# Long convolution with low-rank and dense mixing on eight cores: 64-row convolution of two channels at once, and a regrouped last stage

## The chip, the cores and the metric

The kernel runs on the 8 cores of one Trainium2 chip. Each core has 16 of the 128 samples and does the whole computation on them; the cores don't exchange anything. The metric is the device time of the slowest core in microseconds (us). TensorE is the matrix engine, VectorE (DVE), ScalarE (ACT) and GpSimd (POOL) are the elementwise engines, and SyncE (SP) issues most of the transfers.

## The reference

`x` is (128 samples, 64 channels, 1024 steps), float32. Four layers follow one another, each added to `x`:

```python
# layer 0: a causal convolution with a kernel built from parameters, masked by a length per sample
P = dtA[:, :, None] * arange(1024)                      # dtA: (64 channels, 64 modes), complex
K = 2.0 * einsum('hn,hnl->hl', Cs, exp(P)).real         # (64 channels, 1024 lags)
u_m = u * mask[:, None, :]
y = (causal convolution of u_m with K, by FFT) + u_m * D[:, None]
x = x + y * mask[:, None, :]
# layers 1 and 2: low-rank adapters of rank 16, picked per sample (8 and 64 adapters)
x = x + einsum('bnr,bor->bno', einsum('bni,bri->bnr', x, B[ids]), A[ids])
# layer 3: a 64 x 64 channel mix and a bias, picked per sample (32 of them)
x = x + einsum('bct,bcd->bdt', x, w[subjects]) + bias
```

## The kernel before

**Number format.** Nearly every product is made of float16 halves: a value v is split into high = fp16(v) and low = fp16(v - high), and a product is high*high + high*low + low*high. ScalarE makes the high part by a copy, VectorE or GpSimd the low part by a subtraction.

**Filter tables.** The filter K is made for four groups of channels (`GROUPS`: 0 to 7, 8 to 23, 24 to 43, 44 to 63). For each group GpSimd multiplies out angles (L341, L342) and decay arguments (L336, L337), VectorE reduces the angles to turns (`turns`, L620), ScalarE takes sines and exponentials (`trig`, `decay`), GpSimd weighs them (`weigh`, L344), VectorE multiplies them together (`tables`, L640; its last instruction is L656), and TensorE sums over the modes (`kernel_products`, L811, the small float32 matmuls of L819 with 32 stationary columns in four column blocks of the array). ScalarE and VectorE split the result (L454, L660), and it goes to a table `k_rows` in HBM (`store_k`). Groups 0 and 1 are made ahead of the loop, 2 and 3 inside it.

**Convolution.** Step t is written as block j = t // 128 and row t % 128. For channel h, SyncE loads a table `toep` (L310) in which partition r holds the filter shifted by r, high and low interleaved. The load fills only 64 partitions; VectorE copies it, shifted by 64 steps, into the other 64 (`copy_rows`, L681, L687). Even channels are loaded to the lower 64 partitions, odd ones to the upper (`upper`). `convolve` (L827) then has for each lag of a block (8 lags) three matmuls with 128 rows: stationary is the table's 128 x 128 piece, moving the reversed x (`xh`, `xl`) of (8 - lag) blocks by 16 samples, so 128, 112, ..., 16 columns. Four channels share a PSUM bank (a chunk; 16 chunks). `keep` (L707) then writes the result over x in `xt` where the mask allows, ScalarE makes `x1h` (L480) and VectorE `x1l` (L712).

**Order of work.** Each engine's program is written out by hand; the instructions wait on semaphores only. VectorE's loop goes over the 16 chunks: the copy of the next chunk's first channel, keep(n), the three other copies of the next chunk, low_x1(n-1), then what else is due at that chunk. Between the channels TensorE turns the gathered adapter tables around (`turn_b` L852 with 128 moving columns, `turn_a` L860 with 64, both float32) after the channels in `TURN_B` and `TURN_A`, and multiplies A by B of the two adapter layers after those in `JOIN` (`join` L873), so that layer 2 can be applied to x1 alone. x loads, x_back loads and gathers are issued by GpSimd from a like loop over chunks.

**Last stage.** For each of 8 pairs of samples TensorE does, in this order: the product of z with the mix matrix (`ps_q`, L921), `turn_back` of the next pair (L897, 16 matmuls: x1 back to channel-major), the product `ps_m` (L925), `down` of the next pair (L909, 24 matmuls of 64 columns: x1 times B), and then ten matmuls of 512 columns: six for the channel mix of both samples with a block-diagonal 128 x 128 matrix (L939) and four for the adapters (L943, L944). ScalarE and VectorE between them evacuate: `qf` (L532), `xnh` (L527), `qh` (L538) and the lower output half (L542) on ScalarE; `ql` (L800), `xnl` (L786), `zf` (L792) and the upper output half (L807) on VectorE. The output of a pair is stored by SyncE.

## Time and profile before

| | |
|---|---|
| median of 3 runs | 226.17 us (225.24 to 227.77) |
| the profiled execution | 225.69 us |
| its span on the slowest core (core 6) | 223.9 us (221.1 to 223.9 on the 8 cores) |
| around the span | 1.8 us |
| busy: TensorE, VectorE, ScalarE, GpSimd | 134.8, 169.0, 70.7, 72.1 us |
| mean granted clock of TensorE | 0.873 to 0.892 of full speed |
| moved by transfers | 36.31 MB, 162 GB/s over the span |

The span runs from the first to the last instruction on the core that took longest. A busy matmul count contains overlap, since matmuls are pipelined: the distance between the starts of two matmuls tells what one costs, not its own duration. The granted clock is 1 at 2.4 GHz and 0.5 at 1.2 GHz.

How the rows further down are read: a row of busy time by stretch has the stretch, its length, then busy us and count of instructions for TensorE's matmuls, its weight loads, VectorE, ScalarE and GpSimd, then the mean granted clock, the busy share of the DMA engines and GB/s. A group has line, engine, operation, output<-inputs, shapes and count, then busy us and mean ns of one, then the engine's idle time before it. Chain and timeline rows have start, duration, then what ran; x16 means that sixteen records are merged, and a float32 matmul leaves two records.

### The profile page before, as it was taken

How to read it: one execution, taken by the hardware profiler on the slowest of the kernel's cores; microseconds unless marked ns; L12 is line 12 of the kernel's file. 1: busy time of each engine (PE TensorE's matmuls, PEld its weight loads, DVE VectorE, ACT ScalarE, POOL GpSimd, SP SyncE). 2: the span in 40 equal slices, each digit the busy share in tenths (PEclk: the TensorE clock that was granted, in tenths of full speed). 3: DMA queues.
4: the chain of work that ended last, by engine and by line, in shares of the span. 5: the costliest groups of instructions: out<-in, count | busy, mean ns of one | idle time of the engine just before them, and what ended most of it. 6: DMA issues, size and time to landing. Idle time of an engine off the chain costs nothing.

```text
span 223.9 us, 5425 instructions; the slowest of 8 cores (221.1 to 223.9 us)
## 1 busy us (share of the span) xinstructions
PE 134.8 (60%) x2352; PEld 117.3 (52%) x2352; DVE 169.0 (75%) x275; ACT 70.7 (32%) x106; POOL 72.1 (32%) x65
## 2 busy tenths in 40 slices
PE   0000100631486519948694996857967399999982
PEld 0000000631486519948694996747966386556640
DVE  1899796999939993999499799699899824554441
ACT  2135053006401831254322224213331134334441
POOL 1578794665681096050063053080000000000000
PEclk9999999995558555996999599997999859999998
DMA  4996149725798635999999999997530001222233
GB/s 106 247 341 154 40 163 217 179 32 149 204 259 205 161 100 121 264 236 236 227 191 273 276 188 257 228 235 177 161 95 3 0 3 74 113 97 94 98 136 145
DMA packets 14010, 36.31 MB, mean 162 GB/s; under 512 B 5346, under 2 KB 5538, under 8 KB 13986
## 3 DMA queue, kind: packets, MB, share of 16 engines
q1 hardware_dynamic: 8850, 25.49, 44.6%
q0 software_dynamic: 2992, 10.23, 16.7%
q10 hardware_dynamic: 2144, 0.25, 0.9%
q8 instruction: 18, 0.29, 0.6%
q14 instruction: 6, 0.05, 0.1%
HBM read 31.47 MB, written 4.49 MB: 161 GB/s over the span
## 4 chain that ended last, share of the span: by engine, by line
DVE 51%; PE 30%; issue 8%; ACT 4%; POOL 2%; DMA 1%; ACTq 1%; SPq 0%; DVEq 0%
DVE toep L687 16%; PE ps L841 8%; DVE a_hl L728 5%; PE ps L939 5%; DVE xt L707 4%; PE ps L897 4%; PE ps L860 3%; PE ps L909 3%; DVE x1l L712 3%; DVE k_rounded L627 3%; DVE k_cu L650 2%; PE ps L944 2%; PE ps L925 2%; PE ps L943 2%; DVE work L574 1%
## 5 line engine op out<-in xcount | busy, mean ns | idle before, releaser
L841 PE MATMUL ps<-xh,toep 128*128 128x128 f16 (+7 forms) x1024 | 72.7, 211 | 28.0 <-DVE toep L687 25.2
L841 PEld LDWEIGHTS ps<-xh,toep 128*128 128x128 f16 x1024 | 68.3, 108 | 29.9 <-issue 15.2
L841 PE MATMUL ps<-xl,toep 128*128 128x128 f16 (+7 forms) x512 | 69.5, 211 | 0.1
L687 DVE COPY toep<-toep 64x2048 f16<-64x2048 f16 x64 | 52.5, 820 | 1.9
L841 PEld LDWEIGHTS ps<-xl,toep 128*128 128x128 f16 x512 | 51.8, 108 | 0.2 <-issue 0.2
L819 PE MATMUL ps<-k_v,k_u 128*32 128x32 f32 x128 | 2.6, 243 | 49.2 <-DVE k_v L656 49.2
L819 PEld LDWEIGHTS ps<-k_v,k_u 128*32 128x32 f32 x128 | 2.1, 153 | 49.4 <-issue 26.9
L480 ACT ACTIVATE x1h<-xt 128x512 f16<-128x512 f32 x16 | 10.0, 628 | 42.3 <-DVE xt L707 42.2
L707 DVE COPY_PREDICATED xt<-mask,ps 128x512 f32<-128x512 uint8 x16 | 11.8, 738 | 14.4 <-PE ps L841 14.1
L351 POOL TENSOR_TENSOR xl<-x_back,xh 128x1024 f16<-128x1024 f32 x8 | 17.2, 2145 | 1.2 <-ACT xh L432 1.1
L370 POOL DMA_DIRECT2D xt<-in_x x5 | 3.0, 608 | 42.0 <-DVE x1l L712 42.0
L728 DVE SCALAR_TENSOR_TENSOR a_hl<-work,a_hl 64x1024 f16<-64x1024 f32 x8 | 14.5, 1818 | 0.2
L712 DVE TENSOR_TENSOR x1l<-xt,x1h 128x512 f16<-128x512 f32 x16 | 12.0, 751 | 0.6
L800 DVE TENSOR_TENSOR ql<-ps,qh 64x128 f16<-64x128 f32 x8 | 2.3, 289 | 13.4 <-ACT qh L538 13.4
L786 DVE TENSOR_TENSOR toep<-ps,toep 128x1024 f16<-128x1024 f32 x8 | 9.7, 1215 | 2.6 <-ACT toep L527 2.5
L542 ACT ACTIVATE toep<-ps,wn 128x512 f32<-128x512 f32 x8 | 5.5, 687 | 17.4 <-PE ps L944 17.4
L527 ACT ACTIVATE toep<-ps 128x1024 f16<-128x1024 f32 x8 | 8.2, 1023 | 8.4 <-PE ps L897 8.4
L860 PE MATMUL ps<-const,work 128*128 128x64 f32 x64 | 9.2, 304 | 2.4 <-DVE btl L717 2.4
L432 ACT ACTIVATE xh<-x_back 128x1024 f16<-128x1024 f32 x8 | 8.4, 1046 | 7.2 <-DMA x_back<-in_x_back 6.1
L807 DVE TENSOR_SCALAR toep<-ps,wn 128x512 f32<-128x512 f32 x8 | 6.0, 750 | 5.6 <-PE ps L944 5.6
L860 PEld LDWEIGHTS ps<-const,work 128*128 128x128 f32 x64 | 8.7, 219 | 2.6 <-issue 2.6
L346 POOL TENSOR_TENSOR k_su<-k_su,par 128x640 f32<-128x640 f32 (+1 forms) x3 | 4.3, 1438 | 17.7 <-ACT k_cu L437 17.7
(134 smaller groups left out, 313.6 us busy)
## 6 DMA issues: line engine op xcount, KB each, us to landing
toep<-k_rows SPq DMA_DIRECT2D x64, 272.0 KB, 6.9
out<-toep SPq DMA_DIRECT2D x8, 512.0 KB, 2.7
x_back<-in_x_back POOLq DMA_DIRECT2D x6, 512.0 KB, 9.5
xt<-in_x POOLq DMA_DIRECT2D x5, 512.0 KB, 8.2
xt<-in_x SPq DMA_DIRECT2D x3, 512.0 KB, 9.7
x_back<-in_x_back SPq DMA_DIRECT2D x2, 512.0 KB, 6.8
const<-in_consts SPq DMA_DIRECT2D x1, 288.0 KB
mix<-in_consts SPq DMA_DIRECT2D x1, 256.0 KB
```

Source lines behind the costliest of these rows:

```text
L351: GP.tensor_tensor(m.xl[:, n % XHS, :, :], m.x_back[:, n % XBS, :, :], m.xh[:, n % XHS, :, :], ALU.subtract).then_inc(xl_ready, 1)
L432: S.activation(m.xh[:, n % XHS, :, :], m.x_back[:, n % XBS, :, :], ACT.Copy).then_inc(xh_ready, 1)
L480: S.activation(by_time(m.x1h, n), x_chunk(n), ACT.Copy).then_inc(x1h_ready, 1)
L687: V.tensor_copy(to, of).then_inc(table_copied, 1)
L707: V.copy_predicated(x_chunk(n), m.mask[:].rearrange("p j b h -> p (j b) h"), conv_bank(n).rearrange("p (h t) -> p t h", h=BANK_CH)).then_i ...
L712: V.tensor_tensor(by_time(m.x1l, n), x_chunk(n), by_time(m.x1h, n), ALU.subtract).then_inc(x1l_ready, 1)
L728: V.scalar_tensor_tensor(m.a_hl[others, p, :], m.a_s[rows, p // 2 % 2, :], A_SCALE, m.a_hl[rows, p, :], ALU.mult, ALU.subtract).then_inc(a ...
L786: V.tensor_tensor(m.xnl[:, p % 2, :], turned(p), m.xnh[:, p % 2, :], ALU.subtract).then_inc(xnl_ready, 1)
L841: last = PE.matmul(to[:, d * B:JB], m.toep[:, h % TS, cols, part], xs[:, slot, h % XC, 0:JB - d * B], start=(d == 0 and part == 0 and xs i ...
L860: last = PE.matmul(turned_a[:, j, :, :], m.a_s[:, k % 2, j * P:(j + 1) * P], const(m, "ident_a").rearrange("p (b l r) -> p b l r", b=4, l= ...
L897: last = PE.matmul(turned(p)[:, j * P:(j + 1) * P], xs[:, j, 2 * p:2 * p + 2, :].rearrange("p b h -> p (b h)"), m.ident[:], start=start, s ...
L939: PE.matmul(ps[:, 4 + half, :], w[:, p, :], xs[:, p % 2, cut], start=(i == 0), stop=False)
```

## The change

Convolution:
- A table slot now holds two channels, `channels(q)` = (low, low + 4), the one's in partitions 0 to 63 and the other's in 64 to 127, each filled by the load. The copies on VectorE, `upper` and `copy_rows` are gone. There are 8 slots instead of 10, with two channels each.
- `convolve(q)` handles both channels: 16 lags of 64 steps, three parts, two sides, so 96 matmuls of 64 rows by 128 stationary columns. The sides alternate and write to different banks; four banks are used instead of three (0, 1, 2, 7). The widths are again 128 down to 16, each for two lags.
- x_back comes from the host reordered to half blocks. `x_back` and `xh`, `xl` keep their sizes.
- The loops of VectorE, ScalarE and GpSimd go over 8 groups of 8 channels instead of 16 chunks; the turns and joins come after the pair of their channel. VectorE has turns(2) ahead of the mask, and tables(2) and turns(3), tables(3) at other places. The kernel products of groups 2 and 3 follow pairs 3 and 7 instead of channels 5 and 13.

Last stage:
- `x1h` and `x1l` lie side by side in one tile (`x1`), `bth` and `btl` in `bt`. A matmul now takes one sample's high and low x1 as its 128 stationary columns. `turn_back` makes 16 matmuls without accumulation, with high in rows 0 to 63 and low in 64 to 127, kept as float16 by ScalarE for the first sample (`keep_first`) and by VectorE for the second (`keep_second`). `down` makes 16 matmuls (64 columns) for high and low against high and low.
- The ten matmuls of 512 columns become fourteen: four of 128 x 64, two sets of four of 64 x 64 (`low_terms`, the second after a wait for the first), and two full ones.
- z is copied and not scaled; q is scaled on VectorE (`scale_q`) where ScalarE copied it. The next q product stands at the end of the round, `down` ahead of `turn_back`.
- `mix` has 128 rows (8 small copies per quad instead of 4), `iw` is made by 4 additions instead of 2 and needs no clearing; `a_hl` holds the high rows always in partitions 64 to 127, for which ScalarE makes 12 copies instead of 8.

The core of the diff:

```diff
-TS = 10
+TS = 8
 HALF = P // 2
 TW = L + HALF
-K_AT = (None, None, 1, 3)
-K_AFTER = (None, None, 5, 13)
+LAGS = L // HALF
 XHS = 3
-CONV_BANKS = 3
+CONV_BANKS = (0, 1, 2, 7)
...
+def channels(q):
+
+    low = q // BANK_CH * XC + q % BANK_CH
+    return low, low + BANK_CH
+
+
+def first_pair(g):
+
+    return min(q for q in range(H // 2) if max(channels(q)) >= GROUPS[g][0])
...
+SPLIT_A = (1, 1, 2, 2, 4, 4, 5, 6)
+GATHER_B, GATHER_A = (2, 3), (3, 4)
+K_AFTER = (None, None, 3, 7)
+IW_AT = 3
...
-                def load_toeplitz(h):
-
-                    if h >= TS:
-                        sp.wait_ge(conv_done, h - TS + 1)
-                    rows = loaded_rows(h)
-                    sp.dma_start(m.toep[rows, h % TS, :, :].rearrange("p t s -> p (t s)"),
-                                 bass.AP(m.k_rows.tensor, (h * KPAD + 1) * 2, [[2, HALF], [1, 2 * TW]])
-                                 ).then_inc(toep_loaded[h % TS], 16)
+                def load_toeplitz(q):
+
+                    if q >= TS:
+                        sp.wait_ge(conv_done, q - TS + 1)
+                    low, high = channels(q)
+                    sp.dma_start(m.toep[:, q % TS, :, :].rearrange("p t s -> p (t s)"),
+                                 bass.AP(m.k_rows.tensor, (low * KPAD + 1) * 2, [[(high - low) * KPAD * 2, 2], [2, HALF], [1, 2 * TW]])
+                                 ).then_inc(toep_loaded[q % TS], 16)
...
-                for n in range(CHUNKS - 1):
-                    if n % 2 and n // 2 + XS < XCHUNKS:
-                        load_x(n // 2 + XS)
-                    if n % 2 == 0 and n and n // 2 + 2 < XCHUNKS:
-                        low_x(n // 2 + 2)
-                        if n // 2 + 2 + XBS < XCHUNKS:
-                            load_x_back(n // 2 + 2 + XBS)
+                for n in range(XCHUNKS):
+                    if n and n + 2 < XCHUNKS:
+                        low_x(n + 2)
+                        if n + 2 + XBS < XCHUNKS:
+                            load_x_back(n + 2 + XBS)
...
+                    if n + XS < XCHUNKS:
+                        load_x(n + XS)
...
+                for n in range(XCHUNKS):
+                    if n and n + 2 < XCHUNKS:
+                        high_x(n + 2)
+                    for h in of_group(n):
+                        for jobs, do in ((TURN_B, high_b), (TURN_A, high_at)):
+                            if h in jobs:
+                                do(jobs.index(h))
+                    if n < 2:
+                        high_k(n + 2)
+                        store_k(act, n + 2, range(E))
+                    high_x1(2 * n)
+                    high_x1(2 * n + 1)
+                    if n == 0:
+                        decay(3)
+                        trig(3)
...
-                def copy_rows(h):
-
-                    dve.wait_ge(toep_loaded[h % TS], 16 * (h // TS + 1))
-                    low = m.toep[0:HALF, h % TS, HALF:TW, :].rearrange("p t s -> p (t s)")
-                    high = m.toep[HALF:P, h % TS, 0:L, :].rearrange("p t s -> p (t s)")
-                    to, of = (low, high) if upper(h) else (high, low)
-                    V.tensor_copy(to, of).then_inc(table_copied, 1)
...
-                for h in range(0, BANK_CH):
-                    copy_rows(h)
                 low_k(1)
+                turns(2)
                 make_mask()
-                turns(2)
-                for n in range(CHUNKS):
-                    following = range(BANK_CH * (n + 1), BANK_CH * (n + 2)) if n + 1 < CHUNKS else ()
-                    for h in following[:1]:
-                        copy_rows(h)
-                    keep(n)
-                    for h in following[1:]:
-                        copy_rows(h)
-                    if n:
-                        low_x1(n - 1)
-                    for k in beside(TURN_B, n):
-                        low_b(k)
-                    for k in beside(TURN_A, n):
-                        low_at(k)
-                    for k in beside(JOIN, n):
-                        if k == 0:
-                            dve.wait_ge(mix_loaded, 16)
-                        keep_mix(k)
-                    for g in range(2, len(GROUPS)):
-                        if n == K_TABLES[g]:
-                            tables(g)
-                        if n == K_AT[g]:
-                            low_k(g)
-                            if g + 1 < len(GROUPS):
-                                turns(g + 1)
+                tables(2)
+                for n in range(XCHUNKS):
+                    for h in of_group(n):
+                        for jobs, do in ((TURN_B, low_b), (TURN_A, low_at), (JOIN, keep_mix)):
+                            if h in jobs:
+                                do(jobs.index(h))
+                    keep(2 * n)
+                    keep(2 * n + 1)
+                    if n < 2:
+                        low_k(n + 2)
+                    low_x1(2 * n)
+                    low_x1(2 * n + 1)
+                    if n == 0:
+                        turns(3)
+                        tables(3)
...
+                def keep_second(p):
+                    dve.wait_ge(turned_back, p + 1)
+                    if p >= 2:
+                        dve.wait_ge(mixed_done, p - 1)
+                    V.tensor_copy(m.xn[:, p % 2, 1, :], turned(1)).then_inc(xn1_ready, 1)
+
+                def keep_z(p):
                     dve.wait_ge(z_done, p + 1)
                     if p:
                         dve.wait_ge(q_done, p)
+                    V.tensor_copy(m.zf[:], ps_z).then_inc(zf_ready, 1)
+
+                def scale_q(p):
+                    dve.wait_ge(q_done, p + 1)
+                    V.tensor_tensor(m.qf[:], ps_q, const(m, "q_scale"), ALU.mult).then_inc(qf_ready, 1)
+
+                keep_z(0)
+                keep_second(0)
                 for p in range(PAIRS):
+                    scale_q(p)
                     dve.wait_ge(qh_ready, p + 1)
+                    V.tensor_tensor(m.ql[HALF:P], ps_m[HALF:P], m.qh[HALF:P], ALU.subtract).then_inc(ql_ready, 1)
                     if p + 1 < PAIRS:
+                        keep_z(p + 1)
+                        keep_second(p + 1)
...
-                def convolve(h):
-
-                    if h % XC == 0:
-                        pe.wait_ge(xl_ready, h // XC + 1)
-                    n = h // BANK_CH
-                    if h % BANK_CH == 0 and n >= CONV_BANKS:
-                        pe.wait_ge(x1_ready, n - CONV_BANKS + 1)
-                    pe.wait_ge(table_copied, h + 1)
-                    base = HALF if upper(h) else 0
-                    to = conv_bank(n)[:, (h % BANK_CH) * JB:(h % BANK_CH + 1) * JB]
-                    slot = h // XC % XHS
-                    for d in range(J):
-                        cols = slice(base + P * d, base + P * (d + 1))
+                def convolve(q):
+
+                    group, i = q // BANK_CH, q % BANK_CH
+                    if i == 0:
+                        pe.wait_ge(xl_ready, group + 1)
+                        if group >= 2:
+                            pe.wait_ge(x1_ready, 2 * (group - 1))
+                    pe.wait_ge(toep_loaded[q % TS], 16 * (q // TS + 1))
+                    slot = group % XHS
+                    for d in range(LAGS):
+
+                        first = d // 2
+                        cols = slice(HALF * d, HALF * d + P)
+                        of = slice((1 - d % 2) * JB, (2 - d % 2) * JB - first * B)
                         for part, xs in ((0, m.xh), (0, m.xl), (1, m.xh)):
-                            last = PE.matmul(to[:, d * B:JB], m.toep[:, h % TS, cols, part], xs[:, slot, h % XC, 0:JB - d * B],
-                                             start=(d == 0 and part == 0 and xs is m.xh), stop=(d == J - 1 and part == 1))
+                            for side in range(2):
+                                rows = slice(HALF * side, HALF * (side + 1))
+                                to = conv_bank(2 * group + side)[:, i * JB + first * B:(i + 1) * JB]
+                                last = PE.matmul(to, m.toep[rows, q % TS, cols, part], xs[rows, slot, i, of],
+                                                 start=(d == 0 and part == 0 and xs is m.xh), stop=(d == LAGS - 1 and part == 1))
...
+                    for b in range(2):
+                        for j in range(J):
+                            last = PE.matmul(turned(b)[:, j * P:(j + 1) * P], m.x1[:, j, 2 * p + b, :, :].rearrange("p s h -> p (s h)"),
+                                             m.ident[:], start=True, stop=True)
...
+                mix_q(0)
                 for p in range(PAIRS):
-                    pe.wait_ge(zf_ready, p + 1)
-                    if p:
-                        pe.wait_ge(ql_ready, p)
-                    PE.matmul(ps_q, m.zf[:], m.iw[:, p, :], start=True, stop=True).then_inc(q_done, 1)
                     if p + 1 < PAIRS:
-                        turn_back(p + 1)
+                        down(p + 1)
                     pe.wait_ge(qf_ready, p + 1)
                     PE.matmul(ps_m, m.mix[:, p, :, :].rearrange("k c n -> k (c n)"), m.qf[:], start=True, stop=True).then_inc(m_done, 1)
                     if p + 1 < PAIRS:
-                        down(p + 1)
-                    pe.wait_ge(xnh_ready, p + 1)
-                    pe.wait_ge(xnl_ready, p + 1)
+                        turn_back(p + 1)
                     if p == 0:
                         pe.wait_ge(k_low, len(GROUPS))
                         pe.wait_ge(al_ready, PAIRS)
                     else:
                         pe.wait_ge(out_low, p)
                         pe.wait_ge(out_high, p)
+                    pe.wait_ge(qh_ready, p + 1)
+                    pe.wait_ge(xn0_ready, p + 1)
+                    pe.wait_ge(xn1_ready, p + 1)
+                    cuts = [slice(512 * half, 512 * (half + 1)) for half in range(2)]
+                    own = [slice(H * b, H * (b + 1)) for b in range(2)]
                     for half in range(2):
-                        cut = slice(512 * half, 512 * (half + 1))
-                        for i, (w, xs) in enumerate(((m.iwh, m.xnh), (m.iwh, m.xnl), (m.iwl, m.xnh))):
-                            PE.matmul(ps[:, 4 + half, :], w[:, p, :], xs[:, p % 2, cut], start=(i == 0), stop=False)
+                        for b in range(2):
+                            PE.matmul(ps[own[b], 4 + half, :], m.iwh[:, 2 * p + b, :], m.xn[:, p % 2, b, cuts[half]],
+                                      start=True, stop=False, skip_group_check=True)
                     pe.wait_ge(ql_ready, p + 1)
+
+                    def low_terms(half, stop):
+                        for b in range(2):
+                            PE.matmul(ps[own[b], 4 + half, :], m.iwl[:, 2 * p + b, :], m.xn[0:H, p % 2, b, cuts[half]],
+                                      start=False, stop=stop, skip_group_check=True)
+                            last = PE.matmul(ps[own[b], 5 - half, :], m.ql[HALF:P, own[b]], m.a_hl[HALF:P, p, cuts[1 - half]],
+                                             start=False, stop=stop, skip_group_check=True)
+                        return last
+
+                    low_terms(0, False).then_inc(first_lows_added, 1)
                     for half in range(2):
-                        cut = slice(512 * half, 512 * (half + 1))
-                        PE.matmul(ps[:, 4 + half, :], m.qh[:], m.a_hl[:, p, cut], start=False, stop=False)
-                        last = PE.matmul(ps[:, 4 + half, :], m.ql[:, p % 2, :], m.a_hl[:, p, cut], start=False, stop=True)
+                        PE.matmul(ps[:, 4 + half, :], m.qh[:], m.a_hl[:, p, cuts[half]], start=False, stop=False, skip_group_check=True)
+                    pe.wait_ge(first_lows_added, p + 1)
+                    last = low_terms(1, True)
                     last.then_inc(mixed_done, 1)
+                    if p + 1 < PAIRS:
+                        mix_q(p + 1)
```

## Rows read from the trace of the kernel before

**Rows 1.** Busy us (and instructions) of each engine by stretch.

```profile
84.00:178.50 94.50, 72.10 (x1472) 70.29 (x1472) 80.62 (x110) 27.43 (x35) 22.29 (x18) 0.90 0.79 188
178.50:224.00 45.50, 40.63 (x432) 26.04 (x432) 18.88 (x32) 16.38 (x32) 0.00 (x0) 0.91 0.23 93
```

**Rows 2.** VectorE's groups from 84 to 178.5 us: busy us, mean ns of one.

```profile
L687 DVE COPY toep<-toep 64x2048 f16<-64x2048 f16 x48 | 36.0, 750 | 1.4
```

**Rows 3.** Waits: who waited for whom, us in total, times, longest.

```profile
PE ps L841 <- DVE toep L687: 25.2, 16, 7.4
```

**Rows 4.** The page, rates of transfer in 40 slices.

```profile
GB/s 106 247 341 154 40 163 217 179 32 149 204 259 205 161 100 121 264 236 236 227 191 273 276 188 257 228 235 177 161 95 3 0 3 74 113 97 94 98 136 145
```

**Rows 5.** Chain that ended last, from 176 us: start us, us.

```profile
176.35 0.74 DVE xt L707
...
197.08 0.36 PE ps L921 x2
197.44 1.00 PE ps L897 x16
198.44 0.42 PE ps L925 x2
198.86 0.81 PE ps L909 x24
199.66 1.29 PE ps L939 x6
...
201.82 0.36 PE ps L921 x2
```

**Rows 6.** TensorE's timeline of one channel, full clock: start, duration.

```profile
152.39 0.22 PE L841 MATMUL ps<-xh,toep 128*128 128x128 f16 x1 [3.34 <-DVE toep L687]
...
152.60 0.21 PE L841 MATMUL ps<-xl,toep 128*128 128x112 f16 x1
...
152.75 0.21 PE L841 MATMUL ps<-xl,toep 128*128 128x96 f16 x1
...
152.87 0.20 PE L841 MATMUL ps<-xl,toep 128*128 128x80 f16 x1
...
152.97 0.19 PE L841 MATMUL ps<-xl,toep 128*128 128x64 f16 x1
...
153.25 0.19 PE L873 MATMUL ps<-bth,ath 128*128 128x64 f16 x1
```

**Rows 7.** The same chain, from 80 to 110 us.

```profile
84.94 3.07 PE ps L841 x48
...
105.63 1.96 PE ps L860 x16
```

**Rows 8.** TensorE's timeline, the filter's products, half clock.

```profile
62.60 0.76 PE L819 MATMUL ps<-k_v,k_u 128*32 128x32 f32 x40 [4.05 <-DVE k_v L656]
63.29 0.29 PE L823 MATMUL ps<-d_in,const 1*32 1x5 f32 x8
```

**Rows 9.** Timeline, 41 to 84 us, of VectorE and ScalarE.

```profile
41.05 5.70 DVE L687 COPY toep<-toep 64x2048 f16<-64x2048 f16 x4
...
56.95 1.04 ACT L432 ACTIVATE xh<-x_back 128x1024 f16<-128x1024 f32 x1
...
76.82 3.08 DVE L687 COPY toep<-toep 64x2048 f16<-64x2048 f16 x3
...
83.09 0.82 DVE L656 TENSOR_TENSOR k_v<-k_tv,k_ev 128x640 f32<-128x640 f32 x1
```

**Rows 10.** The page, transfers: KB each, median us to landing.

```profile
toep<-k_rows SPq DMA_DIRECT2D x64, 272.0 KB, 6.9
```

**Rows 11.** The page, VectorE's groups of the last stage.

```profile
L800 DVE TENSOR_TENSOR ql<-ps,qh 64x128 f16<-64x128 f32 x8 | 2.3, 289 | 13.4 <-ACT qh L538 13.4
L786 DVE TENSOR_TENSOR toep<-ps,toep 128x1024 f16<-128x1024 f32 x8 | 9.7, 1215 | 2.6 <-ACT toep L527 2.5
...
L807 DVE TENSOR_SCALAR toep<-ps,wn 128x512 f32<-128x512 f32 x8 | 6.0, 750 | 5.6 <-PE ps L944 5.6
```

222 lines of the change are left out of this document (96 added, 126 removed).

## The prediction

> **What bounds the kernel now.** I read the busy table by stretches first. Three stretches matter: the build-up until the last filter tables are made (to 84 us), the convolution (84 to 178.5 us) and the last stage (178.5 us to the end) [rows 1]. In the convolution VectorE is busy 80.6 of 94.5 us, TensorE's matmuls count 72.1 us although they are pipelined and overlap, and the granted clock averages 0.90. The reader should see that VectorE is the full engine there. The group list of the same stretch says with what: 48 table copies, 36.0 us [rows 2]; the wait list says that TensorE stood 25.2 us for such copies [rows 3]. The page's line of transfer rates shows slices of 228 to 276 GB/s in the convolution, so transfers stand close behind [rows 4]. In the last stage it is the other way round: the chain of waits is TensorE alone, one round of a sample pair being 0.36 + 1.00 + 0.42 + 0.81 + 1.29 + 0.86 (four matmuls of 512 columns, 201.82 less 199.66 less 1.29) = 4.74 us from 197.08 to 201.82 [rows 5].
>
> **Cost of a channel on TensorE, before.** At the full clock (2.4 GHz) one channel's 24 matmuls start between 152.39 and 153.25: 0.86 us. In program order (three matmuls to a width, 128 columns down to 16) the rows' starts give: the first four 0.21 us, 52 ns each; the next three 0.15, 50 each; then 0.12, 40 each; 0.10, 33 each; and the last eleven 0.28, 25 ns each, however narrow [rows 6]. At half the clock (1.2 GHz) two channels take 3.07 us [rows 7].
>
> **The same after the change.** A pair of channels has 96 matmuls (16 lags, 3 parts, 2 sides) of 64 rows instead of 48 of 128; each width comes 12 times. The array works on both row halves if the two sides overlap. No row shows row halves side by side, so bounds from both sides:
> - complete overlap: the pair costs two channels of before, 1.72 us;
> - no overlap: 4 x 0.86 = 3.44 us;
> - overlap limited by the start of each matmul. The nearest row with neighbours in different parts of the array is the filter's products (32 columns, at half the clock): 40 starts in 63.29 - 62.60 = 0.69 us, 17 ns each [rows 8]. At 17 ns a start, two matmuls side by side take at least 35 ns: 0.21 + 0.15 + 0.12 + 14 x 0.035 = 0.97, twice (each width has two lags now) 1.94 us. At the 25 ns of rows 6 they take at least 50: 0.21 + 20 x 0.05 = 1.21, twice 2.42 us.
>
> I take 2.2 us, between these last two: rows 8 is the only one with tiles, but its weights are a quarter as wide.
>
> A rule that speaks against the change is in the Trainium skill, "TensorEngine Tiling (Array Packing)", Instruction Overhead: a matmul pays about 60 cycles however few its columns, so one should not tile a dimension that is already small. By it (an estimate, 25 ns at 2.4 GHz) the pair costs 2.42 us, 5 us more over the stage than my value. The trace agrees where a single tile works (25 ns) and not for neighbouring tiles (17 ns).
>
> **Build-up.** The four copies from 41.05 to 46.75 us go (1.4 us each instead of the mean 0.75 of rows 2; GpSimd works beside them). The low part of group 1's filter and the turns of group 2 stood behind them on VectorE; the copies among and ahead of group 2's tables go too. I count 7.6 us: tables of group 2 near 55 instead of 62.6 us. How much of this reaches the tables of group 3, which ended at 83.91 (83.09 + 0.82)? Against: the chain to them passes through GpSimd's angles, queued behind the low part of the third x chunk, and ScalarE's split of that chunk stays at 56.95, since its load is issued at the same place; this passes on only about 2 us. For: the later part of the chain (turns, sines, weighing, tables) lost time to copies on VectorE as well, three of them 3.08 us at 76.82 [rows 9]. Bounds 2 and 10 us; I take 7: they end near 77. That is nearest to the copies' own sum (5.70 + 3.08 less what the chain hid). TensorE has 8 pairs (16 channels) done by then and stands there; before, 14 channels were done at 84.9. The kernel products take 0.9 us, so 24 pairs are left from 78 us.
>
> **Convolution.** After 78 us: 24 x 2.2 = 52.8 us; the table turns in between, 4 b turns and 4 a turns near 1.96 us and 4 joins of 24 matmuls near 0.81 us at the full clock: 18.9 us [rows 5, 7]; about 3 us for some pairs at half the clock after the wait (a pair at half the clock costs 3.07 if its sides overlap); and the tail, 2.8 us: from 176.35 to 178.5 before [rows 5, 1], and one keep more. Sum 77.5 us: the last stage starts at 155.5 instead of 178.5. Hidden: VectorE without copies has 80.6 - 36.0 = 44.6 us, and 16 more small mix copies and two identities add 4 us, so 49 of 77 us; its waits in program order always have two groups of PSUM ahead of them. ScalarE (27.4 us) gets 4 more a_hl halves, 4 us. Transfers: 16 pairs of tables of 2 x 272 KB [rows 10], three x chunks and two reversed ones of 512 KB, four gathers of as much, 13.6 MB; at 245 GB/s, the middle of rows 4, 56 us: hidden, but close. The eight slots hold 16 channels, deeper than ten slots before.
>
> Moved at no cost: the mask now stands behind the turns of group 2, where VectorE waits for GpSimd anyway. GpSimd drops two clears, and issues each x chunk's load at the end of its group, three groups ahead of use; queued behind its gathers' waits it comes later by some us, with about 12 us of TensorE work still ahead. If that cover were gone, a keep would wait for a 512 KB load, 8 to 10 us once. Sync issues 32 table loads instead of 64, each with the rows of two channels: as many bytes, half the issues. Each waits for both channels' filter groups, which costs only at the first pair of a group (pairs 4, 12, 20), each loaded long before its turn except pair 4, whose group is stored near 46 us (estimate) and used after pair 3. PSUM: the fourth bank of x1 lets two groups of pairs be open; its wait is for keeps two groups back.
>
> **Last stage.** Per pair of samples TensorE has: 16 down matmuls of 64 columns instead of 24 (two thirds of 0.81, 0.54), the small product (0.42), 16 turns (1.00 by its row, 0.88 by starts a little over the 52 ns of 128 columns), four 128 x 64 matmuls of 512 columns side by side two by two (0.43), two sets of four 64 x 64 (0.22 each), two full ones (0.43), and the next q product (0.36): 3.5 us, plus a hole. The hole: the scaling of q moves from ScalarE to VectorE, behind its 0.75 us output copy. The q product is read from 0.4 us on, the output copy runs from 0.1 to 0.85 and the scaling to 1.15 us; TensorE is done with down at 0.8 and waits 0.35. VectorE per round: 1.22 + 0.75 and three small ones at 0.29 = 2.8 us, so it is not the bound [rows 11]. Period 3.85 us, 0.89 less than 4.74, times 8 = 7.1 us. Without overlap of the column tiles and quarters: 1.7 us more, 5.55 us. Rows 8 speak for overlap: 40 matmuls at 17 ns each where two passes of 32 columns at 1.2 GHz alone take 53 ns.
>
> **Sum.** Span: 223.9 - 23.0 - 7.1 = 193.8 us. The profiled execution's own time was 225.69, 1.8 above its span: 195.6. The median of three runs, 226.17, is 0.5 above that. Forecast 196 us.
>
> **Rivals.**
> 1. Transfers take the lead. With complete overlap (1.72 us) TensorE would need 66 us after 78, and the loads 56 to 60 us: the stage ends no earlier than 78 + 60 + 5 = 143 us, total 143 + 38.4 + 1.8 = 183. For it: slices at 276 GB/s already; against: eight slots ahead. Chance 0.08.
> 2. The row halves don't overlap, or TensorE is granted half the clock all along: 24 x 3.44 + 18.9 + 5.8 = 107 us from 78: 185, last stage 45.5 - 7.1 = 38.4, total 225: no change. At half the clock a pair costs 3.07 and the turns more, with nearly the same sum. For it: no row shows row halves at work, and rows 7 show half the clock after TensorE's wait for tables; against: it waits little once VectorE is free. Chance 0.09.
> 3. Slower: tiles of the array are served one after the other, in rows and columns alike. Then the pair costs 3.44 and the last stage's period 5.55: 185 + 38.4 + 13.6 + 1.8 = 239 us. It decides from 2.9 us a pair on, since the last stage then loses 0.81 x 8 = 6.5 us: (178.5 - 6.5 - 78 - 24.7) / 24. Against: rows 8. Chance 0.10.
> 4. The start of a matmul costs 25 ns in any tile, 2.42 us a pair and thus 5 us more, and the build-up gains only 2 us, 5 more: 206 us. For it: rows 6; against: rows 8. By the Trainium skill's rule above the pair costs what it does here. Chance 0.20.
> Forecast, 189 to 202 us: 0.53.
>
> **The numbers.** Faster by over 1%: 0.53 + 0.08 + 0.20 = 0.81; within 1% (about what a measurement of this kernel can tell from no change): 0.09; slower: 0.10. The range leaves out the cases at 225 and 239: 183 to 216 us, the upper part for a stage partly at half the clock.
>
> **What would show each step.** VectorE near 120 us busy over the span and no copies; the third set of tables ending near 77 us; convolution pairs starting 1.9 to 2.4 us apart at the full clock; no wait of TensorE for VectorE over 1 us between 78 and 150; output copies 3.85 us apart. Wrong if pairs are 3 us apart or more at the full clock, if TensorE waits for tables' loads, or if the output copies are over 4.7 us apart.

## The result, and time and profile after

The changed kernel takes 455.91 us (median of four runs, 454.65 to 456.96) where the kernel before took 226.97 in the same session: the ratio is 2.017, its 95% interval 2.008 to 2.026. Forecast were 196 us and a range of 183 to 216. The time is double, and not one of the four rivals gives it. In some executions the cores of one die take longer at a lower granted clock; medians here are over all runs of a kernel, ratios over the runs without it.

The page of the changed kernel (busy times, tenths in 40 slices, rates, queues, chain by line, transfers):

```profile
PE 166.9 (37%) x3856; PEld 150.0 (33%) x3856; DVE 119.6 (26%) x237; ACT 75.8 (17%) x102; POOL 67.8 (15%) x63
...
PE   0000222322232152225343525342534223337995
...
DMA  7931421114113221221132131211111111100233
GB/s 178 267 96 51 129 92 54 55 56 130 54 54 97 90 91 52 92 92 54 54 124 99 54 90 54 92 53 54 52 53 54 54 54 54 52 36 3 103 131 138
...
q8 instruction: 30, 0.49, 0.4%
...
DMA toep<-k_rows 69%; SPq L311 13%; PE ps L891 2%; DVE toep L795 1%; PE ps L946 1%; PE ps L940 1%; PE ps L954 1%; PE ps L924 1%; DMA k_rows<-khl 1%; DMA const<-in_consts 1%; DVE work L573 1%; PE ps L833 1%; DVE work L611 1%; DVE qf L781 0%; DVE x L704 0%
...
toep<-k_rows SPq DMA_DIRECT2D x32, 544.0 KB
```

The reader is to see that no engine is busy: TensorE 37%, VectorE 26%, and the DMA engines stand at one to three tenths through the whole convolution. In half of the convolution's slices the rates sit at 51 to 56 GB/s and in the others they reach 130 at the most, where the kernel before moved up to 276 in its convolution [rows 4]. So little is moved because the way is narrow, not because it is full. VectorE's 119.6 us are the "near 120" of the forecast. 82% of the chain that ended last are table loads and SP's queue with them.

Its waits (who waited for whom, us in total, times, longest), where [rows 3] had 25.2 us for copies:

```profile
PE ps L833 <- DMA toep<-k_rows: 229.4, 31, 11.6
```

One stretch of 50 us (columns as in [rows 1]), and the one line of SP that issues the loads (duration ns: least, median, most):

```profile
360.00:410.00 50.00, 15.85 (x476) 15.46 (x478) 5.35 (x13) 2.29 (x3) 0.00 (x0) 0.57 0.12 48
```

```profile
L311 SPq DMA_DIRECT2D toep<-k_rows x32: 555/10502/15672, 32.6 to 371.2; - x32
```

A share of 0.12 of 16 engines is two engines. SP's queue is held 10.5 us by each load, 32 times: 336 us. In the 10.5 us one load brings 544 KB, 53 GB/s. TensorE does a pair in some 3 us and waits up to 11.6 us for the next. The end of the convolution and two output copies, in the chain that ended last:

```profile
407.46 3.15 PE ps L833 x96
...
421.57 0.75 DVE toep L795
...
425.78 0.75 DVE toep L795
```

A round of the last stage is 425.78 - 421.57 = 4.21 us; before it was 4.74 [rows 5], and 3.85 were forecast. TensorE's timeline of that round (start, duration; idle before):

```profile
421.77 0.63 PE L903 MATMUL ps<-bt,x 128*128 128x64 f16 x16
...
422.58 0.49 PE L924 MATMUL ps<-qf,mix 128*128 128x128 f32 x2 [0.17 <-DVE qf L781]
422.90 1.06 PE L891 MATMUL ps<-ident,x 128*128 128x128 f16 x16
...
423.89 0.62 PE L940 MATMUL ps<-toep,iwh 128*64 128x512 f16 x4
...
424.44 0.40 PE L946 MATMUL ps<-toep,iwl 64*64 64x512 f16 x1
...
424.78 0.61 PE L954 MATMUL ps<-a_hl,qh 128*128 128x512 f16 x2
...
425.32 0.40 PE L946 MATMUL ps<-toep,iwl 64*64 64x512 f16 x1
...
425.66 0.49 PE L912 MATMUL ps<-iw,zf 128*128 128x128 f32 x2
```

The tiles do overlap: four matmuls of 512 columns in half the array's columns take 424.44 - 423.89 = 0.55 us, four in its quarters 0.34. The hole for the scaling of q is 0.17 us, half of what was forecast.

So two questions: why a load holds two engines, and whether the rest of the forecast would have held without that.

### The profile page after: what moved, and what is told of

The parts are those of the page before. It is cut to its first block, busy times and chain, and to the rows that moved or that the text cites. A ratio compares the mean times of both kernels' runs of the same rounds, so it can differ in the third digit from the quotient of the medians.

```text
span 454.7 us, 8363 instructions; the slowest of 8 cores (452.0 to 454.7 us)
## 1 busy us (share of the span) xinstructions
PE 166.9 (37%) x3856; PEld 150.0 (33%) x3856; DVE 119.6 (26%) x237; ACT 75.8 (17%) x102; POOL 67.8 (15%) x63
## 3 DMA queue, kind: packets, MB, share of 16 engines
q1 hardware_dynamic: 8914, 25.78, 15.4%
## 4 chain that ended last, share of the span: by engine, by line
DMA 71%; SPq 13%; PE 7%; DVE 7%; issue 1%; ACT 0%; DVEq 0%
DMA toep<-k_rows 69%; SPq L311 13%; PE ps L891 2%; DVE toep L795 1%; PE ps L946 1%; PE ps L940 1%; PE ps L954 1%; PE ps L924 1%; DMA k_rows<-khl 1%; DMA const<-in_consts 1%; DVE work L573 1%; PE ps L833 1%; DVE work L611 1%; DVE qf L781 0%; DVE x L704 0%
## 5 line engine op out<-in xcount | busy, mean ns | idle before, releaser
L833 PE MATMUL ps<-xh,toep 64*128 64x128 f16 (+7 forms) x2048 | 100.1, 245 | 238.1 <-DMA toep<-k_rows 229.4
L833 PEld LDWEIGHTS ps<-xh,toep 64*128 64x128 f16 x2048 | 92.0, 127 | 241.7 <-DMA toep<-k_rows 189.5
L833 PE MATMUL ps<-xl,toep 64*128 64x128 f16 (+7 forms) x1024 | 96.7, 244 | 0.0
L833 PEld LDWEIGHTS ps<-xl,toep 64*128 64x128 f16 x1024 | 67.1, 128 | 0.0
L709 DVE TENSOR_TENSOR bt<-ps,bt 128x1024 f16<-128x1024 f32 x4 | 4.9, 1224 | 85.8 <-ACT bt L462 85.8
L482 ACT ACTIVATE x<-xt 128x512 f16<-128x512 f32 x16 | 9.7, 628 | 89.8 <-DVE xt L699 85.1
L844 PE MATMUL ps<-const,b_s 128*128 128x128 f32 x64 | 12.4, 371 | 0.0
L704 DVE TENSOR_TENSOR x<-xt,x 128x512 f16<-128x512 f32 x16 | 10.4, 691 | 5.7 <-ACT x L482 5.2
L844 PEld LDWEIGHTS ps<-const,b_s 128*128 128x128 f32 x64 | 11.6, 281 | 0.1
L720 DVE SCALAR_TENSOR_TENSOR a_hl<-work,a_hl 64x1024 f16<-64x1024 f32 x8 | 9.7, 1218 | 6.3 <-ACT a_hl L478 5.8
```

The costliest lines, as they stand in the source:

```text
L482: S.activation(by_time(m.x1h, n), x_chunk(n), ACT.Copy).then_inc(x1h_ready, 1)
L704: V.tensor_tensor(by_time(m.x1l, n), x_chunk(n), by_time(m.x1h, n), ALU.subtract).then_inc(x1l_ready, 1)
L709: V.tensor_tensor(m.btl[:, :, own, :], turned_table.rearrange("p j (b r) -> p j b r", b=4), m.bth[:, :, own, :], ALU.subtract).then_inc(bt ...
L720: V.scalar_tensor_tensor(m.a_hl[0:HALF, p, :], m.a_s[own, p // 2 % 2, :], A_SCALE, m.a_hl[own, p, :], ALU.mult, ALU.subtract).then_inc(al_ ...
L833: last = PE.matmul(to, m.toep[rows, q % TS, cols, part], xs[rows, slot, i, of], start=(d == 0 and part == 0 and xs is m.xh), stop=(d == LA ...
L844: last = PE.matmul(turned_table[:, j, :], m.b_s[:, k % 2, j * P:(j + 1) * P], const(m, "ident_b"), start=True, stop=True)
```

## The experiments

Theory E: an engine count. The load of a pair has an access pattern of [channel 2][row 64][bytes], 2 outermost, and by this theory a load is dealt out by this first count: two engines. Rival B: two channels in one load, its double size or its 128 partitions, is what is slow. Rival M: the 64-row matmuls or their waits are slow, and the loads only follow. Beside them stands the question whether the forecast holds once the load is mended.

**One load for each channel.** The changed kernel, with this edit alone:

```diff
-  sp.dma_start(m.toep[:, q % TS, :, :]..., bass.AP(..., [[(high - low) * KPAD * 2, 2], [2, HALF], [1, 2 * TW]])
+  for side, h in enumerate((low, high)):
+      sp.dma_start(m.toep[HALF * side:HALF * (side + 1), q % TS, :, :]..., bass.AP(..., [[2, HALF], [1, 2 * TW]])
-  pe.wait_ge(toep_loaded[q % TS], 16 * (q // TS + 1))
+  pe.wait_ge(toep_loaded[q % TS], 32 * (q // TS + 1))
```

> The changed kernel with each pair's table loaded by two transfers of one channel (64 rows outermost in the source) instead of one whose source has the 2 channels outermost. Theory E (the outermost count of 2 puts a load on two of the 16 DMA engines; the changed kernel shows a DMA share of 0.12 while it only loads tables, and 10.5 us for 544 KB): the loads use all engines again, TensorE's waits for tables go, and the rest of the prediction is tested: 190 to 205 us, a pair of channels 1.9 to 2.5 us apart at the full clock. Rival M (the 64-row matmuls or their waits are slow, the loads only follow): still over 350 us. Rival B (reading two channels interleaved is slow in HBM whatever the pattern's order): about 200 us too; the next kernels tell it from E.

Measured 234.85 us (five runs, 233.29 to 235.36) beside 226.93 for the kernel before. 221 of the 229 us lost are back, so rival M falls: the matmuls are the same. The time is above the 190 to 205 us expected. Its page:

```profile
PE 139.4 (60%) x3856; PEld 122.1 (52%) x3856; DVE 121.7 (52%) x237; ACT 75.8 (33%) x102; POOL 68.2 (29%) x63
...
DMA  5998249669999599979987997697500000224223
...
q8 instruction: 30, 0.49, 1.0%
```

The transfers are full again, and no wait of TensorE for tables is left. But 234.85 is not 196: there is a second miss behind the first. Its waits show it, and the chain that ended last shows where:

```profile
PE ps L834 <- issue: 37.1, 17, 5.4
```

```profile
62.67 4.01 issue
66.67 4.25 PE ps L834 x110
70.92 3.87 issue
74.79 3.92 PE ps L834 x91
...
80.08 0.69 PE ps L808 x40
...
83.44 5.36 issue
...
162.74 1.82 PE ps L834 x96
```

TensorE stands in the middle of pairs, with all operands there, for nothing that a semaphore explains ("issue"). The chain lists 110 and 91 matmuls after the first two pauses; the busy table counts 128, and as many weight loads, from each pause to the next:

```profile
66.50:74.50 8.00, 4.25 (x128) 4.11 (x128) 4.60 (x7) 3.24 (x4) 6.24 (x6) 0.71 0.94 232
74.50:79.40 4.90, 3.93 (x128) 3.81 (x128) 0.00 (x0) 0.00 (x0) 1.64 (x2) 0.50 0.67 224
...
88.50:95.50 7.00, 3.68 (x128) 3.59 (x128) 1.91 (x2) 1.58 (x2) 2.80 (x2) 0.50 1.07 237
```

The queue list says what comes in such pauses. Transfers of instructions from 62.67 to 66.67 us (count, MB, share):

```profile
q8 instruction: 1, 0.02, 1.4%
```

There is one such transfer in this pause, one in that of 70.92, one in that of 83.44, and none in the 4.25 us of work between the first two. There are 30 in the kernel, 18 in the kernel before. The changed kernel has 3856 matmuls and 3856 weight loads instead of twice 2352: 3008 instructions in 12 more blocks of 16 KB, about 250 to a block. That fits the 256 instructions (128 matmuls and their weight loads) that lie between two pauses. The times of the blocks fit as well: all 13 such pauses over 1 us from 59 to 189 us end 1.3 to 1.7 us after a block has landed, the first three at 66.67, 74.78 and 79.61 us behind blocks that landed at 65.26, 73.41 and 78.12 us. Theory F, new here: the convolution now runs through its instructions faster than their blocks come in beside full transfers.

Two tries to steer the engine count, [HALF // 2, 4] ahead of [2, HALF // 4] in the kernel above and [HALF, 2] ahead of [2, HALF // 2] in the kernel before, tell nothing: in both the blocks follow one another without a gap and are together the same pattern as without them, and SP's line of the loads stays at 0.60 and 0.44 us (0.58 and 0.44 without the edit).

> As the two-load kernel, but each load's source is written as 4 blocks of 16 rows outermost (same bytes, same rows, same order). Theory E: four engines per load, about 2.6 us for 272 KB (half of 10.5 for twice the bytes), 64 loads of them 168 us from about 33 us on, so 235 to 280 us, and a DMA share near 0.25 between x loads. Rival B: as the two-load kernel, near 200 us.

> The kernel before, unchanged but for the source of its table load, written as 2 blocks of 32 rows outermost instead of 64 rows. Theory E: two engines per load, 5.2 us for 272 KB, 64 loads 336 us, so 390 to 440 us in all, without any other part of the change. Rival B (two channels in one load) and rival M (the matmuls): 226 us as before.

They took 232.18 and 225.33 us, no change; both expectations missed. The next two have a stride one row (two elements) short, so that the blocks overlap and can't be joined. The tables are then wrong in their values and the same in size.

**The kernel before with two blocks outermost.** One channel a load, 272 KB, 64 loads, 64 partitions, as before. It changes the table's rows from the 33rd on:

```diff
-  bass.AP(m.k_rows.tensor, (h * KPAD + 1) * 2, [[2, HALF], [1, 2 * TW]])
+  bass.AP(m.k_rows.tensor, (h * KPAD + 1) * 2, [[HALF - 2, 2], [2, HALF // 2], [1, 2 * TW]])
```

> The kernel before with its table load (272 KB, one channel) read as two blocks of 32 rows whose distance (62 elements) can't be joined to one count of 64, so the outermost count stays 2 (the second block reads the filter one lag off, so the convolution's result is shifted there). The first try at this wrote 2 blocks that do join, and nothing changed. Theory E (outermost count 2, two DMA engines): 5.2 us a load, 64 in a row, 390 to 440 us without any other part of the change. Rival B (two channels in one load): 226 us.

Measured 461.05 us beside 226.9, above the 390 to 440 expected. One edit of a pattern doubles a kernel that has nothing else of the change. Its load line and its wait:

```profile
L310 SPq DMA_DIRECT2D toep<-k_rows x64: 475/5149/10022, 31.9 to 384.1; - x64
```

```profile
DVE toep L687 <- DMA toep<-k_rows: 249.1, 60, 8.4
```

**Four blocks outermost,** in the changed kernel with one load a channel ([HALF // 2 - 2, 4] ahead of [2, HALF // 4]; it changes the tables' rows from the 17th on).

> The two-load kernel with each source written as 4 blocks of 16 rows at a distance of 30 elements, which can't be joined (three of four blocks read the filter some lags off). Theory E: four DMA engines a load, half of the 5.15 us that 272 KB took on two: 2.6 us, 64 of them 166 us from 33 us on, with the gathers' and x loads' share on the same engines on top: 240 to 290 us, DMA share near 0.25 to 0.35.

Measured 292.16 us, just above what was expected. Its load line:

```profile
L312 SPq DMA_DIRECT2D toep<-k_rows x64: 500/2468/6313, 33.2 to 224.0; - x64
```

The count sets the rate: 272 KB take 5.15 us with 2 outermost and 2.47 us with 4, that is 54 and 113 GB/s, 27 and 28 GB/s for each of two or four engines. With 64 outermost the line lasts 0.44 us in the kernel before, and its transfers reach 276 GB/s in the convolution [rows 4]. The busy share goes with it: 0.13 of 16 engines in the first kernel from 330 to 350 us, 0.27 in the second from 195 to 224 us. Theory E holds. Rival B falls: these loads have the old size and 64 partitions. The Trainium skill, "DMA: Bandwidth & Descriptors", section "Why a DMA increments its semaphore by 16 and not by 1", has the rule: a DMA uses the largest number of engines up to 16 that divides the outermost count of both its patterns. The traces agree, with 0.12 and 0.13 of 16 engines for a count of 2 and 0.27 for 4.

**Theory F: without most loads.** The changed kernel with one load a channel, but only the first eight pairs' tables loaded; the other 24 pairs are computed from those.

> The two-load kernel (234.9 us) with only the first 8 pairs' tables loaded; the later 24 pairs use them again, so their result is another channel's. TensorE's instructions are the same. Theory F (TensorE stalls because its own instruction blocks, 30 of 16 KB, come late on DMA engines that are full with tables; 37 us of its idle time there have no releaser but issue): DMA share falls under 0.4 after 62 us, the issue waits before convolution matmuls fall under 8 us, and the time to 190 to 200 us. Rival G (the sequencer can't issue 96 small matmuls faster, whatever the transfers): issue waits and time stay, 230 to 235 us.

Measured 210.86 us, above what was expected. With the transfers busy for a quarter of the time (0.25 from 62 to 187 us) TensorE still waits:

```profile
PE ps L835 <- issue: 22.9, 18, 3.4
```

37.1 us became 22.9, the longest 5.4 became 3.4; fewer than 8 us were expected. So full transfers make late blocks later, but they are late without them: theory F needs this second half. The rival, that TensorE can't start 96 small matmuls any faster whatever the transfers, doesn't give pauses that depend on the loads; and here too all 12 pauses over 1 us between 58 and 165 us end 1.2 to 1.6 us after a block has landed. The other 10 us of the difference of 24 were not traced to a wait; the granted clock is higher, 0.89 from 62 to 187 us where the kernel with all loads has 0.78 from 81 to 192.

**Twice the matmuls in the kernel before.** Each matmul of the convolution is split in two of half the columns; copies, loads and weights stay.

> The kernel before with each convolution matmul split into two of half the columns: 3072 of 128 rows instead of 1536, the same moving columns in sum, same transfers and copies, nothing on row halves. Theory F (TensorE's instruction blocks come too slowly beside full transfers): 30 blocks instead of 18 and TensorE's issue waits before these matmuls go from 15 us to over 35 us, time 240 to 260 us. Rival G2 (stalls come from the row halves): issue waits stay near 15 us and the time within 5 us of the kernel before, since VectorE is the bound.

```profile
q8 instruction: 30, 0.49, 0.9%
...
PE ps L843 <- issue: 14.6, 10, 4.8
```

Measured 250.46 us beside 226.35. The time and the 30 blocks are as expected, the pauses are not: its weight loads, by which the 15 and the 35 us were counted, wait 19.9 us in place of 15.4. Its matmuls wait 14.6 in place of 2.7, while their waits for table copies fell from 25.2 us [rows 3] to 12.2. So the pauses grow without tiles of half the rows, and the run is slower where the rival expected it within 5 us of the kernel before; how much of the 24 us is theirs and how much the second start of every matmul, this run can't say.

**Loads one pair at a time.** As with one load a channel, and SP waits for the tables of a pair before it issues the next pair's, so that fewer bytes are in the queues ahead of an instruction block.

> The two-load kernel, with SyncE waiting for a pair's tables to land before it issues the next pair's. Same bytes. Theory F: if the instruction blocks wait behind queued table rows, fewer of these are queued: issue waits fall to 10 to 25 us and the time to 210 to 230 us. If they wait only because the engines' bandwidth is shared, it stays within 3 us of 234.9; if the loads' own latency of 7 us now limits, 32 x 7 = 224 us of loads, slower: over 250 us.

```profile
PE ps L836 <- DMA toep<-k_rows: 74.2, 25, 6.7
```

Measured 274.73 us (ratio to the kernel before 1.208, interval 1.198 to 1.219). The pauses of the weight loads fell from 39.6 to 12.2 us, but the loads became the bound. While TensorE waits 74.2 us for tables, its instruction blocks have time to come, so the fall doesn't show that the shorter queues did it. It is no repair.

**The two sides one after the other.** As the kernel with most loads left out, with a pair's 48 matmuls of the lower rows first and then the 48 of the upper ones, instead of in turns.

> As the kernel with the later loads left out, but each pair's 48 matmuls of the lower rows come first and then the 48 of the upper rows, instead of one and one. If neighbouring matmuls on different row halves overlap (the prediction's bound 1.72 to 2.42 us a pair at the full clock against 3.44), this takes 1.0 to 1.6 us more a pair, 24 to 40 us in all. If matmuls on row halves don't overlap, no change.

Measured 257.7 us. Compared are the spans of cores 4 to 7: 241 to 243 us instead of 202 to 206, some 38 us more, as expected. A pair on core 4, at a granted clock of 0.99 on the mean, in its chain (a record is missing):

```profile
130.85 3.46 PE ps L835 x95
```

That is 3.46 us instead of 1.82, and the forecast's bound without overlap was 3.44. The total grows by less than 32 times the difference because the pauses are gone (TensorE's weight loads wait 1.5 us for "issue" instead of 25.4): a slower engine doesn't outrun its instructions. So in the change's order the row halves do overlap.

**The last stage alone.** The kernel before with only the change's last stage: x1's two parts side by side, q scaled by VectorE, the small matmuls in quarters, and 32 copies into the mix table instead of 16.

> The kernel before, with only the last stage of the change (high and low x1 side by side, 14 matmuls of 512 columns in tiles, q scaled on VectorE) and the tiles it needs; convolution, copies and table loads are those of before. The changed kernel shows its rounds 4.21 us apart against 4.74. Theory: 7 to 8 rounds of 0.53 us less, so 3.5 to 4.5 us under the kernel before: 222 to 224 us. Rival: the side by side writes of x1 and the extra small copies (8 for 4 a quad, 12 halves for 8 on ScalarE) land on the full VectorE in the convolution and take it back: 225 to 228 us.

Measured 228.9 us beside 226.35: ratio 1.0113, interval 1.0069 to 1.0157. That is above both what the theory and what its rival expected. The rounds are 4.2 us as in the whole change, and still it is slower, by 1%. Chain, VectorE's group of mix copies, and one of its products of the last filter tables:

```profile
184.74 1.04 PE ps L914 x16
...
192.94 0.75 DVE toep L811
...
197.14 0.75 DVE toep L811
```

```profile
L737 DVE TENSOR_SCALAR mix<-ps 16x32 f32<-16x32 f32 x32 | 5.9, 186 | 0.9
```

```profile
83.66 3.09 DVE L653 TENSOR_TENSOR k_v<-k_tv,k_ev 128x640 f32<-128x640 f32 x1
```

The last stage starts at 184.74 us instead of 178.5 [rows 1]. The stage gives 0.53 x 8 = 4.2 us, and 6.2 us are lost ahead of it, where VectorE is full. VectorE's total is 177.2 us instead of 169.0. Of the 8.2 us the 16 mix copies more are 3.0, two more additions for `iw` 1.3, and the last stage itself 3.0. The additions to `a_hl` take 2.0 less, the copies 0.5 more. Another 2.3 are the one product above: it took 3.09 us where the kernel before has 0.82 [rows 9], and the last tables end at 86.75 us instead of 83.91. It is slow like this on seven of the eight cores, and on none in the kernel before. Why was not tried, so not all of the 6.2 us can be called the price of the stage's preparation.

**Table copies for ScalarE.** That last stage again, with every fourth table copy (15 of 64) made by ScalarE:

```diff
-  V.tensor_copy(to, of).then_inc(table_copied, 1)
+  def by_scalar(h): return h % 4 == 3 and h > 3
+  ...
+  S.activation(to, of, ACT.Copy).then_inc(scalar_copied, 1)
```

> The kernel with the last stage alone changed, and every fourth table copy (15 of 64) done by ScalarE instead of VectorE. VectorE is full in the convolution, 0.75 us a copy: if it is the only bound there, 11 us less than the kernel with the last stage alone. If TensorE's instruction blocks or the tables' transfers are close behind, 2 to 6 us less. If ScalarE's copy (about 2 us) comes late for TensorE, no gain or slower.

Measured 221.12 us (ratio 0.978, interval 0.974 to 0.983). It is 7.8 us under the kernel without these copies, less than the 11 us expected if VectorE alone held it, and it beats the kernel before. The same in the kernel before, with its own last stage:

> The kernel before with every fourth table copy made by ScalarE (15 of 64) and its own last stage. Two theories of where the 7.8 us went that such copies gave the kernel with the new last stage (228.9 to 221.1 us). Theory G: VectorE is full in the convolution with either last stage, 11 us of copies less give about 7.8 us in both; the kernel is at 217 to 220 us, below 221.1, the last stage starts near 171 us (before 178.5) and its rounds stay 4.74 us. Rival: the copies only gave back the 6 us that the new last stage's own work had put on VectorE, and beyond that TensorE's matmuls and their late instructions hold; then the kernel is at 223 to 226 us and the last stage starts at 175 us or later.

Measured 219.27 us beside 226.65 (ratio 0.967, interval 0.962 to 0.972), the shortest of the kernels that leave nothing out. Two rounds of its chain, and its copies:

```profile
176.76 0.36 PE ps L932 x2
...
181.50 0.36 PE ps L932 x2
```

```profile
L293 DVE COPY toep<-toep 64x2048 f16<-64x2048 f16 x49 | 40.5, 827 | 1.4
...
L515 ACT ACTIVATE toep<-toep 64x2048 f16<-64x2048 f16 x15 | 28.6, 1909 | 13.4 <-DMA toep<-k_rows 13.1
```

The rounds keep their 4.74 us and start 6.1 us earlier (by [rows 5] the first of the kernel before is at 201.82 - 4 x 4.74 = 182.86). Theory G holds in the total; by the 6.1 us the last stage starts near 172.4 us, later than the 171 that it said. A copy costs ScalarE 1.91 us and VectorE 0.83, and still pays, because VectorE was the full engine and ScalarE was not. The new last stage makes this kernel 1.9 us slower again, as it made the kernel before 2.5 us slower; with it the slow product of the last tables is there again (3.09 us on seven of eight cores), and here it isn't (0.82 on all).

## Why the prediction was wrong

**The step that failed** is in "Moved at no cost": "Sync issues 32 table loads instead of 64, each with the rows of two channels: as many bytes, half the issues." The bytes are the same, the engines are not. The transfers were priced as "13.6 MB; at 245 GB/s, the middle of rows 4, 56 us: hidden, but close", with the rate of loads whose outermost count is 64. With the count of 2 the table loads alone took 32 x 10.5 = 336 us. The diff showed the pattern, and the page's rate was read as the memory's, not as that of 16 engines. That step is 221 of the 260 us between forecast and time.

**The other 39 us,** in the kernel with one load a channel (234.85 for 196, or 232.7 of span for 193.8):

- Build-up: the products from the last tables end at 80.8 us, forecast 78. The tables themselves were early: they end at 73.6 us on this core and from 73 to 78 on all, forecast near 77. The step that failed is "TensorE has 8 pairs (16 channels) done by then and stands there". It was still busy with these pairs, after 8.8 us of pauses (4.01 + 3.87 + 0.90 by the chain) and at a mean granted clock of 0.58 from 59 to 80 us.
- Convolution: from 80.8 to 191.75 us, 111 us where 77.5 were summed. By the chain the pauses for instructions are 27.8 us of it, a term the sum didn't have, and turns and joins 24.7 us where the sum had 18.9: several ran at half the clock (a turn 3.6 to 3.7 us instead of 1.98). The 24 pairs took 55.5 us without their pauses, 2.31 each, where the sum had 52.8 + 3; the tail took 2.8 as summed.
- Last stage: 41.0 us instead of 38.4. The step was "the small product (0.42), 16 turns ..., four 128 x 64 matmuls of 512 columns side by side two by two (0.43), two sets of four 64 x 64 (0.22 each), two full ones (0.43)". By the starts in the timeline after, these four sets take 0.55, 0.34, 0.54 and 0.34 us, some 0.12 more each and 0.47 in all, while the round is 0.36 longer. The turns take 0.99 for 0.88 and down 0.63 for 0.54; the small product takes 0.32 for 0.42, the q product 0.33 for 0.36, and the hole 0.17 for 0.35. Why a change of tile costs 0.12 us was not tried; between some of the sets there is also a wait of TensorE for its own matmuls. The gain of its rounds was 4.2 us and not 7.1.

**What held.** A pair of channels starts in 1.82 us at the full clock (162.74). The forecast took 2.2, between 1.94 (17 ns a start) and 2.42 (25 ns a start), with 1.72 for complete overlap. The pair lies under both and close to complete overlap: 96 starts, 19 ns each. The estimate from the Trainium skill, "TensorEngine Tiling (Array Packing)", Instruction Overhead, 2.42 us by its overhead of each matmul, is not borne out by this trace for neighbouring row halves. With the sides apart a pair costs 3.46 us. So the missing overlap of rivals 2 and 3 is excluded, and by the 1.82 us so is the 2.42 of rival 4. VectorE's 119.6 us are as forecast. For the kernel with one load a channel rival 3's 239 us lie nearest, by accident: its tiles served one after the other aren't what the trace shows. Rival 1, in which transfers take the lead and the time falls to 183, named the right resource with the wrong sign.

The text did name "if TensorE waits for tables' loads" as a way of being wrong, and gave it no price.

**What stays open.** That the pauses are late instruction blocks rests on the count of blocks, the 256 instructions between pauses, and the blocks that land 1.2 to 1.7 us ahead of their ends; no run moved the instruction blocks alone. Why the blocks are late even beside light transfers is open. Of the 24 us between the kernels with all and with few loads 14 are pauses. No version of the 64-row convolution came under 210.86 us, and that one loads too little.

## What to carry to other kernels

Look at the outermost count of each access pattern that an edit gives a DMA, not at its bytes: two channels in one load turned 16 engines into two and doubled the kernel's time, and two loads in its place took 221 us of that back. Whoever halves the work of a matmul doubles the instructions, and near 20 ns apart these have to be fetched as well: count the instruction blocks and look for "issue" in the middle of a run of matmuls. Where one engine is full, a copy that costs another one twice as long can still pay (219.3 us from 226.7), and an edit of a later stage whose preparation lands on the full engine can lose what the stage gains.

## What the runs showed of the hardware

- The rate of a load follows its outermost count: 54 GB/s at 2, 113 at 4, and with 64 all transfers together up to 276 in the convolution. The loads with the small counts also hold SP's queue: 10.5 us (544 KB) or 5.15 us (272 KB) a load at 2, 2.47 at 4, 0.44 at 64.
- Matmuls of 64 rows in alternating halves of the array started 19 ns apart (96 in 1.82 us) at the full clock.
- TensorE can outrun its own instructions: pauses of up to 5.4 us, 128 matmuls and 128 weight loads apart where they are densest, 37.1 us in one kernel beside full transfers and 22.9 beside light ones. They end 1.2 to 1.7 us after a 16 KB block of instructions has landed. The Trainium skill, "Runtime: NRT & Kernel Launch", section "Instruction fetch mechanics", has the cost of a 16 KiB boundary "mostly hidden". The trace agrees with its 256 instructions to a block; the cost doesn't, with 12 more blocks than before and 37.1 us of pauses of the matmuls instead of 2.7 (of the weight loads 39.6 instead of 15.4).
- The granted clock was lower where TensorE paused: the kernel with one load a channel had 0.50 (1.2 GHz) from 74.5 to 79.4 us, after pauses of 4.01 and 3.87 us, and 0.78 on the mean from 81 to 191.7 us; the kernel before had 0.90 in its convolution [rows 1]. The kernel with the sides apart, which hardly paused, had 0.98 to 0.99 over the whole span on cores 4 to 7.
- One and the same product on VectorE (128 x 640, float32) took 0.82 us or 2.7 to 3.1 us by kernel and core; what slows it is open.
